# Values of the wide attentions made in flat tiles of 128 context rows, by way of memory

### What does this kernel compute?

```python
def attention(x, context, Wq, Wk, Wv, Wo, bo):      # L1x: HEADS 16, L3x: HEADS 8
    q = (x @ Wq).reshape(B, Nq, HEADS, 64).transpose(0, 2, 1, 3)
    k = (context @ Wk).reshape(B, 77, HEADS, 64).transpose(0, 2, 1, 3)
    v = (context @ Wv).reshape(B, 77, HEADS, 64).transpose(0, 2, 1, 3)
    attn = softmax(einsum('bhid,bhjd->bhij', q, k) * 64 ** -0.5)
    return einsum('bhij,bhjd->bhid', attn, v)...reshape @ Wo + bo
```

### What was edited?

Values are made for 128 consecutive rows of the context of all batches (a flat tile f) and one half c of the columns, with the flat context as weights, 96x128. A tile goes over the borders of batches, so its rows don't lie where `values` reads them. ACT copies the tile to one of two staging tiles, SP stores it to memory (`flat_values`), and after the last tile of a turn SP waits for the stores and fetches the turn's 308 rows into vals as 77 rows by 4 batches, one DMA for each half. A tile on the border of two turns is made for the first of them and kept in memory for the other. The first values of a turn wait for the fetch. The order of the jobs is another: a value job behind every second key as long as more than two are left, the rest at the end, and x at two thirds. The first scores of a turn wait for the last key (or for x, if that is later). To have room for the staging tiles, the weights of L0x are put into memory that is given back after L0x.

```diff
-        jobs = [("k", h) for h in range(heads)] + [("x", 0)] + [("v", i) for i in range(4 * HU)]
-        J = len(jobs)
+        ROWS = 4 * NK
+        flat_tiles = [range(ROWS * t // P if t == ready else -(-ROWS * t // P), -(-ROWS * (t + 1) // P)) for t in range(NTURN)]
+        values_of = [[("v", (f, c)) for f in flat_tiles[t] for c in range(HU)] for t in range(NTURN)]
+
+        def mingled(t):
+
+            found, left = [], list(values_of[t])
+            for h in range(heads):
+                found.append(("k", h))
+                if h % 2 and len(left) > 2:
+                    found.append(left.pop(0))
+            found += left
+            found.insert(2 * len(found) // 3, ("x", 0))
+            return found
+
+        jobs_of = [mingled(t) for t in range(NTURN)]
+        tokens_at = [jobs_of[t].index(("x", 0)) for t in range(NTURN)]
+        scores_after = [max(tokens_at[t], jobs_of[t].index(("k", heads - 1))) for t in range(NTURN)]
+        value_jobs = [job for t in range(ready, NTURN) for job in values_of[t]]
+        value_number = {job[1]: k for k, job in enumerate(value_jobs)}
...
             elif t + 1 < NTURN:
+                J = len(jobs_of[t + 1])
                 found = [(t + 1, j) for j in range(J * i // (3 * TU), J * (i + 1) // (3 * TU))]
...
+        S = 2
+        staged = [sb(f"staged{i}", [P, 512]) for i in range(S)]
+        v_stored, v_fetched = [sem(f"v_stored{i}") for i in range(S)], [[sem(f"v_fetched{i}{u}") for u in range(HU)] for i in range(2)]
+        flat_context = context[:, :, :].rearrange("p b k -> p (b k)")
+        flat_values = nc.dram_tensor(f"{name}_flat_values", (HU, NBATCH * NK, 512), F32).ap()
...
-            if t >= 2:
-                act.wait_ge(values_done, (t - 1) * TU)
-            act.copy(vals[t % 2][:, b, c:c + 512], bank[0:NK, :]).then_inc(act_out, 1)
+            if i >= S:
+                act.wait_ge(v_stored[i % S], 16 * (i // S))
+            act.copy(staged[i % S][0:m, :], bank[0:m, :]).then_inc(act_out, 1)
...
-                last = pe.matmul(bank[0:NK, :], context[:, 4 * t + b, :], wv[:, c:c + 512], start=True, stop=True)
+                last = pe.matmul(bank[0:m, :], flat_context[:, P * f:P * f + m], wv[:, 512 * c:512 * c + 512],
+                                 start=True, stop=True)
...
-                by_dve, by_act = outs_by((t, heads))
+                by_dve, by_act = outs_by((t, tokens_at[t] if t < ready else scores_after[t]))
...
-            if b == 0 and u == 0 and t >= ready:
-                pe.wait_ge(act_out, outs_by((t, J - 1))[1])
+            if b == 0 and t >= ready:
+                pe.wait_ge(v_fetched[t % 2][u], 16 * ((t - ready) // 2 + 1))
...
+            for t in range(ready, NTURN):
+                for j, (what, job) in enumerate(jobs_of[t]):
+                    if what != "v":
+                        continue
+                    f, c = job
+                    k = value_number[job]
+                    sp.wait_ge(act_out, outs_by((t, j))[1])
+                    sp.dma_start(flat_values[c, P * f:P * f + rows_of(f), :], staged[k % S][0:rows_of(f), :]).then_inc(v_stored[k % S], 16)
+                for i in range(S):
+                    sp.wait_ge(v_stored[i], 16 * len(range(i, k + 1, S)))
+                if t >= 2:
+                    sp.wait_ge(values_done, (t - 1) * TU)
+                for u in range(HU):
+                    sp.dma_start(vals[t % 2][:, :, 512 * u:512 * u + 512],
+                                 flat_values[u, ROWS * t:ROWS * (t + 1), :].rearrange("(b k) d -> k b d", k=NK)
+                                 ).then_inc(v_fetched[t % 2][u], 16)
```

More of the change, by code:

```diff
@@ L145, in jobs_at @@
             if t + 1 < NTURN and t + 1 < ready:
-                found = [(t + 1, heads)] if i == 9 * HU else []
+                found = [(t + 1, tokens_at[t + 1])] if i == 9 * HU else []
             elif t + 1 < NTURN:
+                J = len(jobs_of[t + 1])
                 found = [(t + 1, j) for j in range(J * i // (3 * TU), J * (i + 1) // (3 * TU))]
@@ L153, in kind @@
         def kind(job):
-            return job[1] if job[1] in ("t", "l") else jobs[job[1]][0]
+            return job[1] if job[1] in ("t", "l") else jobs_of[job[0]][job[1]][0]
         TAIL = 10 if post else 3
@@ L166, in wide_attention_stage, with rows_of @@
         first_bank = [turn_bank[0], turn_bank[1], out_bank, proj_bank]
+        S = 2
[3 more added lines that the diff above has]
+        flat_values = nc.dram_tensor(f"{name}_flat_values", (HU, NBATCH * NK, 512), F32).ap()
+        def rows_of(f):
+            return min(P, NBATCH * NK - P * f)
         def first_variances(dve, b):
@@ L228, in take_keys @@
                 return
-            dve.tensor_copy(keys[t % 2][:, jobs[j][1], :, :],
+            dve.tensor_copy(keys[t % 2][:, jobs_of[t][j][1], :, :],
                             prep_bank[k % 2][:, 0:4 * NK].rearrange("p (b k) -> p b k", b=4)).then_inc(keys_out, 1)
@@ L335, in take_others @@
                 return
-            i = jobs[j][1]
             if what == "x":
@@ L339, in take_others @@
                 return
-            b, c = i // HU, i % HU * 512
-            if t >= 2:
-                act.wait_ge(values_done, (t - 1) * TU)
-            act.copy(vals[t % 2][:, b, c:c + 512], bank[0:NK, :]).then_inc(act_out, 1)
+            i = value_number[jobs_of[t][j][1]]
+            m = rows_of(jobs_of[t][j][1][0])
+            if i >= S:
+                act.wait_ge(v_stored[i % S], 16 * (i // S))
+            act.copy(staged[i % S][0:m, :], bank[0:m, :]).then_inc(act_out, 1)
         def exponents(act, n):
@@ L411, in do_job @@
                 return
-            i = jobs[j][1]
+            i = jobs_of[t][j][1]
             if what == "x":
@@ L419, in do_job @@
             else:
-                b, c = i // HU, i % HU * 512
-                last = pe.matmul(bank[0:NK, :], context[:, 4 * t + b, :], wv[:, c:c + 512], start=True, stop=True)
+                f, c = i
+                m = rows_of(f)
+                last = pe.matmul(bank[0:m, :], flat_context[:, P * f:P * f + m], wv[:, 512 * c:512 * c + 512],
+                                 start=True, stop=True)
             last.then_inc(job_ps, 1)
@@ L3362, in build @@
         passing = ctx.enter_context(ExitStack())
-        w0, first = keep("L0x", dict(wq="L0_xattn_q_w", wk="L0k", wv="L0v", wo="L0o", bo="L0_xattn_proj_b",
-                                     bq="L0_xattn_q_b", bk="L0kb", bv="L0vb"), packed_shapes(CTX), passing)
         w1, later1 = keep("L1x", dict(wqT="L1qT", wkT="L1kT", wv="L1_xattn_Wv", wo="L1o", bo="L1_xattn_bo"), wide_shapes(8), passing)
         gate1, laterg = keep("L1f", dict(wg="L1f_wg"), dict(wg=[P, 24]), passing)
+        starting = ctx.enter_context(ExitStack())
+        w0, first = keep("L0x", dict(wq="L0_xattn_q_w", wk="L0k", wv="L0v", wo="L0o", bo="L0_xattn_proj_b",
+                                     bq="L0_xattn_q_b", bk="L0kb", bv="L0vb"), packed_shapes(CTX), starting)
         later = later1 + laterg + later3 + laters + [(net.iota, t["iota"]), (net.ids, t["token_ids"])]
@@ L3388, in build @@
         packed_attention_stage(nc, net, spec("L0x", 16), w0, later=later, first=dict(x=t["x"], loads=first))
+        starting.close()
         with ExitStack() as part:
```

### What did one profiled run look like?

How to read it: one execution, slowest core, us unless ns; L and a number is a source line. 1 busy time by engine, 2 the same in 40 slices (tenths; PEclk the granted TensorE clock), 3 DMA queues, 4 the chain that set the end, 5 groups by cost and what they waited for, 6 DMA issues and landing times. The chain is left out here.

```text
span 2453.6 us, 39151 instructions
## 1 busy us (share of the span) xinstructions
PE 1994.3 (81%) x14383; PEld 1408.9 (57%) x14383; DVE 1542.0 (63%) x3706; ACT 1122.1 (46%) x2221; POOL 991.9 (40%) x886
## 2 busy tenths in 40 slices
PE   5887789799999976863493788699589788889998
PEld 3666579666666754431393456467367566654443
DVE  6996512367767764978413875511498598966775
ACT  4886434244444433224331566333144467654442
POOL 3544255344343223747475742162576200112332
PEclk9997799899999988985696888899699899999999
DMA  3000478300000014989792100432231100002221
GB/s 111 1 2 12 160 225 222 104 14 10 12 12 10 1 35 151 330 265 296 252 324 86 27 14 1 145 98 78 67 120 51 40 2 2 2 36 74 78 78 48
DMA packets 127192, 220.56 MB, mean 90 GB/s; under 512 B 19782, under 2 KB 65775, under 8 KB 122425
## 3 DMA queue, kind: packets, MB, share of 16 engines
q1 hardware_dynamic: 103132, 155.77, 19.3%
q0 software_dynamic: 23872, 62.29, 9.0%
HBM read 153.05 MB, written 64.95 MB: 89 GB/s over the span
## 5 line engine op out<-in xcount | busy, mean ns | idle before, releaser
L389 POOL TENSOR_TENSOR L1x_soft<-L1x_soft,L1x_rinv 128x616 f32<-128x616 f32 x64 | 77.7, 1215 | 211.4 <-DVE L1x_rinv L318 211.1
L2069 ACT ACTIVATE L3f_hT<-banks,L3f_b 128x512 f32<-128x512 f32 x128 | 88.0, 687 | 137.2 <-PE banks L2088 130.4
L2014 DVE TENSOR_TENSOR L3f_hT<-L3f_hT,L3f_spread 128x512 f32<-128x512 f32 x128 | 99.7, 802 | 35.2 <-ACT L3f_hT L2069 32.8
L2579 POOL DMA_INDIRECT L0e_rows<-xn_rows,L0f_token_of x78 | 77.9, 999 | 108.3 <-issue 61.7
L2101 PE MATMUL banks<-L3f_hT,L3f_w 128*128 128x512 f32 x256 | 121.4, 598 | 0.0
L2088 PE MATMUL banks<-L3f_xT,L3f_w 128*128 128x512 f32 x256 | 120.1, 592 | 0.6 <-PEq L664 0.6
L2895 ACT ACTIVATE L0e_hT<-banks,L0e_w 128x256 f32<-128x256 f32 x156 | 69.2, 473 | 97.5 <-PE banks L2938 97.5
L821 POOL TENSOR_TENSOR L0x_soft<-L0x_soft,L0x_rinv 128x1232 f32<-128x1232 f32 x32 | 71.9, 2247 | 100.5 <-DVE L0x_rinv L746 100.5
L2579 POOL DMA_INDIRECT L1h_rows<-xn_rows,L1f_token_of x72 | 74.9, 1040 | 76.6 <-POOLq L2332 46.8
L2911 DVE TENSOR_TENSOR L0e_y<-banks,L0e_w 128x256 f32<-128x256 f32 x39 | 16.5, 424 | 123.4 <-PE banks L2947 123.4
L2579 POOL DMA_INDIRECT L2e_rows<-xn_rows,L2f_token_of x64 | 63.9, 999 | 73.7 <-POOLq L2332 39.9
(11 more groups left out here) (596 smaller groups left out, 5872.8 us busy)
## 6 DMA issues: line engine op xcount, KB each, us to landing
hidden<-L1h_hid SPq DMA_DIRECT2D x24, 768.0 KB, 5.2
L0e_w<-in_L0f_w SPq DMA_DIRECT2D x39, 320.0 KB, 3.5
L0e_w<-in_L0f_w SPq DMA_DIRECT2D x39, 258.0 KB, 3.2
mixed<-L1m_out SPq DMA_DIRECT2D x32, 256.0 KB, 4.1
L3f_spread<-L3f_gates SPq DMA_DIRECT2D x8, 1024.0 KB, 7.3
L3x_keys<-L_keys SPq DMA_DIRECT2D x6, 1232.0 KB
xn_rows<-L1f_xn_all SPq DMA_DIRECT2D x3, 2048.0 KB, 8.7
L1h_w<-in_L1f_w SPq DMA_DIRECT2D x24, 256.0 KB, 5.4
```

The source lines that it names most:

```text
L389: pool.tensor_tensor(tile, tile, rinv[n % 2][:, :].unsqueeze(2).to_broadcast([P, U, NK]), ALU.mult).then_inc(probs_ready, 1)
L2014: dve.tensor_tensor(tile, tile, spread[t % 2][:, e, :], ALU.mult).then_inc(weighed, 1)
L2069: act.activation(hT[m % 3][:, c, :], hid_bank[(FC * m + c) % 4][:, :], ACT.Relu, bias=b1[:, FC * e + c:FC * e + c + 1]).then_inc(hid_out, 1)
L2579: return pool.indirect_dma_start(out, None, net.xn_rows[:, :], bass.IndirectOffsetOnAxis(routed.token_of[:, tile:tile + 1], 0), bounds_che ...
```

### What were the times without the change?

| what | us |
|---|---|
| median of 3 runs | 2456.21 (2450.27 to 2457.06) |
| the profiled execution, its own time | 2455.36 |
| its span, first to last instruction | 2453.6 |
| PE busy | 1994.3 (81%) |
| DVE busy | 1542.0 (63%) |
| ACT busy | 1122.1 (46%) |
| POOL busy | 991.9 (40%) |

### Faster or slower?

Change in run time: -0.58%.

Over 14 runs each the changed kernel took 2445.5 us (median), the kernel before 2460.3: ratio 0.9942, interval 0.9923 to 0.9961. Timed again later beside others it had 0.9953 (0.9933 to 0.9972). So it is about 0.5% faster. Single runs of either kernel scatter by 10 us and more, so all that follows compares stretches of traces, and ratios only where they settle something. One run of the kernel `gathers`, further down, took 4730 us, nearly twice all others, and is left out of its median and ratio. The profiled execution's span is 2442.0 us, 11.6 under that of before; the forecast had 10.9.

What follows compares the result with a forecast made beforehand. TensorE's full queue was taken to bound L1x and L3x. Terms of -18.4 us for L1x and +7.5 for L3x gave -10.9, from a median of 2456.21 to 2445.3 us (-0.44%); 8-in-10 range 2434 to 2454.

Steps and rivals of the forecast that it cites:

- Fewer value jobs: 20 jobs fewer in L1x, 2 in L3x, at 0.90 us each, less wider weight loads: -17.0 and -1.5 us.
- The order in L1x: Value jobs among the keys shorten TensorE's wait before the scores, net 0.45 us in each of 6 turns: -2.7 us.
- x in L1x's first turn: Transposes of normalized tokens come one place earlier, so more work stands behind the wait for VectorE's normalization: +1.3 us.
- x in L3x: Transposes at place 7 wait 2.63 us for VectorE's normalize in two turns: +5.0 us, and +4.0 for the lowered clock.
- The way by memory: Store and fetch of values in L1x and L3x fit before the first use, tightest in the last turns: 0 us.
- anything outside of the two stages moves: Sign that the forecast is wrong: only L1x and L3x were to change, all other parts to stay.
- (a): Rival: the order heals L1x's stalls and L3x's waits cost no clock, up to -26.2 us, 2430 to 2439; chance 0.12.
- (b): Rival: the moved x eats the gain, L3x +10 and L1x's first turn +4, leaving -4.5 us, 2452; chance 0.18.
- (c): Rival: values come late at each turn's beginning in L1x and L3x, about +35 us, 2480; chance 0.05.
- (d): Rival: values come 1 to 3 us late only in the last turns, +2 to +8 us, 2447 to 2453; chance 0.07.

Runs made afterwards that it cites:

- gathers: The changed kernel with GpSimd's gathers of L1x's first turn spread, x left where the change put it: 2449.3 us, ratio 0.9953 to the kernel before.
- way_77_keys: way_77 with the jobs in the old order (keys, x, values), so only the way by memory is added to the kernel before: 2456.1 us, ratio 0.9996.
- keys_first: The changed kernel with the jobs in the old order (all keys, x, all values): 2441.8 us, ratio 0.9914 to the kernel before.
- x_late: The changed kernel with x (transposes of the normalized tokens) later, before the last key in L3x, last two in L1x: 2443.6 us, ratio 0.9926.
- late_gathers: x_late with GpSimd's gathers of L1x's first turn spread instead of in one row: 2432.6 us, ratio 0.9886 to the kernel before.
- fetch_twice: The changed kernel with each turn's values fetched twice, the second time after the first has landed: 2455.3 us, ratio 0.9975 to the kernel before.
- way_77: The changed kernel with tiles of 77 rows instead of 128, mingled order and way by memory kept: 2471.1 us, ratio 1.0032 to the kernel before.

### Why was the prediction right?

The time came out at 2445.5 where 2445.3 was forecast. That is closer than the steps deserve. The forecast took 10.9 us off a median of 2456.2 from 3 runs; over 14 runs the kernel before has 2460.3, so the difference of the medians is 14.8 us, 0.6% where 0.44% was forecast. The steps are therefore taken one by one, with kernels that differ in one thing only. For L1x the length is taken from its first values to its last; it was 394.0 us before and 375.6 after.

**Fewer value jobs (-17.0 in L1x, -1.5 in L3x): right.** way_77_keys and keys_first differ in nothing but the tile (77 or 128 rows), and L1x takes 392.8 us in the one (496.31 to 889.13) and 375.5 in the other (497.64 to 873.15): -17.3. A stretch with two jobs fewer has PE busy for 2.2 us less (49.86 to 47.65), one with four fewer for 2.9 us less (46.99), and there the idle time fell as well, from 2.73 to 1.99. In L3x the turns 4 to 6 are 2.3 us shorter by the same comparison (1853.18 to 1920.64 against 1837.12 to 1902.32). The wide weights showed at place 0 alone: 0.96 us from 638.64 to 639.60 against 0.92, a load of 188 ns against 149. By the turns' plan that is 22 jobs x 0.04 = 0.9 us, where I had 1.0.

**The order in L1x (-2.7): the waits moved as forecast, the gain was half of it.** In turns with 6 value jobs the old 1.51 us piece is 0.92, and the new one at the routing picks, for which 0.25 stood, is 0.43; all idle time went from 2.73 to 2.18 us. But not all of this is the order's. keys_first, in the old order, has the same work: over the five full turns it takes 247.20 us (549.35 to 796.55), the mingled order 247.13 (550.32 to 797.45). Where 4 value jobs are made the old order has less idle time too, 1.99 us against the 2.07 of the mingled one. The order's whole gain, 1.4 us, is that of the turn behind these (46.78 to 45.41). What the step left out is that the turns with 4 value jobs would have lost idle time in the old order as well.

**x in L1x's first turn (+1.3): the price was right, the balance beneath it was not seen.** 4.24 us before x for a forecast of 4.2, and the turn is 1.5 us longer than keys_first's (53.21 against 51.71), whose other jobs lie in another order too; with the gathers spread that order makes no difference (46.77 and 46.75). With 2 value jobs gone it is still 0.6 us shorter than before (53.78). But I took VectorE's normalization as what holds this turn. x_late, gathers and late_gathers show two holds of nearly equal length, one behind the other: normalization, then POOL's row of gathers.

**x in L3x (+5.0 and +4.0): mechanism right, clock over-sized.** 2.65 us of idle for a forecast of 2.63, twice, and the clock fell to 0.50 behind both. x_late takes out 7.9 us with the two waits; 5.3 of these are the idle time, so the clock cost 1.3 us each and not 2 (PE's busy time in the two turns gives 1.5: 23.76 and 25.14 us against 22.17 and 23.77). Over the three last full stretches L3x grew by 4.3 + 3.3 - 1.0 = 6.6 us (the last one, 19.38 to 18.34, from the two traces' starts of values at 1900.33, 1919.71 and 1886.52, 1904.86), where 7.5 stood.

**The way by memory (0): right,** by way_77_keys. One estimate in it was off: the last fetch of L1x moved its 1232 KB at 176 GB/s, not at 281 as the fetch in the earlier trace rows, so it took some 8 us from issue and not 5.5. It fitted with about 1 us to spare, since the store was quicker: the last tile's copy ended at 831.17, and the fetch was issued 2.6 us later. fetch_twice shows that this turn is the tightest.

**What the sum did not hold.** L1x as a whole is 18.5 us shorter for a forecast of -18.4. That is partly luck: fewer jobs -17.3, order and x together 0.05 more (where -2.7 + 1.3 = -1.4 stood), and 1.2 that came off the first turn in way_77_keys already and that nothing in the sum explains. L1x ends 17.9 us earlier (the last turn's transposes for the router, behind a wait of 4.29 us in both, start at 879.90 instead of 897.77); with L3x's turns at +6.6 that is -11.3 for -10.9. The rest of the 11.6 is made of differences of 1 to 3 us, of either sign, in parts whose work was not edited. The prediction named "anything outside of the two stages moves" as a sign of being wrong, and some of it is more than scatter. From L3x's last values to the end the kernel before takes 525.0 us (1928.60 to 2453.6) and the changed one 528.3 (1913.75 to 2442.0). way_77 and way_77_keys are both at 524.8 there, and the eight traces of kernels with tiles of 128 rows at 526.5 to 528.7. So the change costs some 1.5 to 4 us behind L3x, which the sum had at nothing; why is open. The part between L1x and L3x, 873.6 to 886.5 us in the eleven traces, shows no such pattern.

**The rivals.** (a) was wrong: the stalls stayed. (b) was right about where L3x's loss comes from (7.9 us for its 10), not about L1x, where the first turn still became shorter. (c) and (d) didn't come; fetch_twice is what (d) would look like. The two edits that the study adds take back what (b) names: late_gathers is at 0.9886, its median 16 us under that of the changed kernel beside it (2432.6 and 2448.5), of which the turns explain 6.4 + 7.9 = 14.3.

### What carries over to other kernels?

Where an engine's queue is full, price a job from start to start and count jobs; the detour of its product through memory is free as long as the first use is further away than store and fetch, and the tightest place is where the queue runs empty of other work. A job that waits for another engine belongs behind all that doesn't depend on it: one place too early cost twice 2.65 us here, and the clock on top. A job whose product another step waits for must not slip behind other work either: one place later for the last key was 2.1 us of idle time per turn in way_77. When a removed wait brings nothing, look at which queue used the wait to catch up, and mend both.

### What did the runs show of the hardware?

Idle times of TensorE of 2.1 us were followed by the granted clock at 0.5 in several turns of way_77 (mean PEclk 0.91 and 0.97) but not in all of them (1.00), though the turns are alike; the 1.51 us in each turn of the kernel before and of way_77_keys were never followed by a fall. The turns with a fall were 1.6 and 5 us longer than the one without (54.56 and 57.92 against 52.97). That a fall depends on more than the length of the idle time is all that these rows show.

Two fetches by SP went at 281 and 176 GB/s, with the DMA engines busy for 0.78 and 0.64 of the time. They differ in what is read (keys and values of a turn in one block each, or 2 KB rows for each of 77 partitions and 4 batches from one flat block) and in where it goes (the keys fill 128 partitions); the runs don't tell which difference counts.
